# Inverse vector norms on GpSimd: one power per four gathered pairs in place of seven

## The chip, the cores and the metric
The kernel runs on one core of a Trainium2 chip. The metric is the device time of one execution in microseconds (us).

## The reference
Two graph layers over 100,000 nodes (160 features: 64 scalars and 32 vectors of 3) and 25,000 edges, sorted by `dst`. Layer 0, cut to what matters here:

```
rhat = edge_attr / norm(edge_attr, axis=-1, keepdims=True)      # edge_attr: 25000 x 3
sh1  = sqrt(3) * rhat
w    = relu(edge_feature @ W_fc1) @ W_fc2
xs, xv = (x_s @ W_nl0)[dst], (x_v @ W_nl1)[dst]                 # gathered by dst
tp   = products of w, xs, xv and sh1 (scalar, dot, outer, cross)
agg  = segment_sum(tp, src, 100000) / 32                        # scattered by src
x    = layernorm(x + gated(agg @ W_out + x @ W_skip))
```

Layer 1 has the same form with `edge_attr_4` and no norm, gathers by `src` and sums by `dst`. The norm of the edge vectors is used in layer 0 alone.

## The kernel before
The kernel has four stages in a row: edges of layer 0, nodes of layer 0, edges of layer 1, nodes of layer 1. Edges are padded to 25,088 and come in 98 pairs of two tiles of 128 edges; two pairs make a quad, so there are 49 quads. Each engine has its own program, written out by hand, and semaphores tie them together.

In an edge stage one pair goes this way. GpSimd gathers two tiles of rows from DRAM (`gather`, line 467, one indirect DMA a tile) into one of 40 slots of `arena`. TensorE computes the hidden layer and turns the rows (`features`, lines 691 to 694), then multiplies (658, 659); ScalarE copies out of PSUM (807 to 835); VectorE makes the products with the unit vectors (`products`, 986 to 999); TensorE makes the messages (702 to 705) and adds up rows of equal key within a quad (681); ScalarE copies each half quad into `arena` (`accumulated`, 823, one of 17 slots); GpSimd adds a quad's four tiles into the table `sums` in DRAM with four indirect DMAs (`scatter`, line 480).

The table of layer 0 must be zero before the first scatter. SyncE fills it with 32 DMAs (`zero_part`, line 337), at most three in flight, between the loads of hidden inputs (347) and key rows (352). The second table (layer 1) is filled by 88 smaller DMAs of the same line, each two released by a landed scatter of layer 0 (`zero_after`).

GpSimd's order in layer 0 is set by the loop at the end of `pool_edges` and by `gather`: 56 pairs are gathered ahead, then come scatter of quad 0, one pair's gather, scatter of quad 1, one pair's gather and so on; from quad 43 on there is nothing left to gather. A scatter waits until the four of the quad before it have landed (`L.scattered`), the first for the zero fills. A gather waits for the gather seven pairs back and, from pair 40 on, for its slot.

VectorE puts the squared norms of all edges into `vec_n` at the start. The power -0.5 of them is taken on GpSimd (line 459, into `vec_r`), 14 tiles (7 pairs) at a time, ahead of the gather of each seventh pair. VectorE turns `vec_r` into unit vectors (970) when its `products` reach each seventh pair.

Of the kernel before, what the change touches and what calls it, by code (L numbers as in the profile page):

```python
# [25 lines left out]
PAIRS = -(-N_EDGES // (2 * TILE))  # L26
# [18 lines left out]
FIRST_ZERO1, ZERO1_PER_QUAD = 44, 2  # L45
HID_SLOTS, KEY_SLOTS, GATHERS = 7, 4, 7
GOT_SLOTS, ACC_SLOTS = 40, 17
NORM_PAIRS = 7
WARM_PRODUCTS = 5


# [53 lines left out]
def build_gnn(nc, t_in, out):  # L105
# [11 lines left out]
    with ctx:  # L117
# [127 lines left out]
        def filled(k, total, slots, n):  # L245

            return k * len(range(n % slots, total, slots)) + n // slots + 1
# [204 lines left out]
        def pool_edges(pool, L):  # L452
            gp = nc.gpsimd

            def gather(n):
                b, g = n % GOT_SLOTS, n % GATHERS
                if L.k == 0 and n % NORM_PAIRS == 0:
                    tiles = slice(2 * n, 2 * (n + NORM_PAIRS))
                    gp.tensor_tensor(vec_r[:, tiles], vec_n[:, tiles], minus_half[:, tiles], ALU.pow).then_inc(s_vec_r, 1)
                if n >= GATHERS:  # L460
                    pool.wait_ge(gathered[g], 32 * filled(L.k, PAIRS, GATHERS, n - GATHERS))
                if n >= GOT_SLOTS:
                    pool.wait_ge(L.features_up, n - GOT_SLOTS + 1)
                    if L.k == 1:
                        pool.wait_ge(L.geo_ready, n - GOT_SLOTS + 1)
                for a in range(2):
                    gp.indirect_dma_start(  # L467
                        L.got[b][:, a, :], None, L.rows, bass.IndirectOffsetOnAxis(ap=L.gather_key[:, 2 * n + a:2 * n + a + 1], axis=0)
                    ).then_inc(gathered[g], 16)

            def scatter(q):
                pool.wait_ge(L.acc_ready, 2 * q + 2)
                pool.wait_ge(L.sidx_ready, q + 1)
                if q >= 1:
                    pool.wait_ge(L.scattered, 64 * q)
                else:
                    for n, zeroed in enumerate(s_zeroed[L.k]):
                        pool.wait_ge(zeroed, 16 * len(range(n, ZERO_DMAS[L.k], len(s_zeroed[L.k]))))
                for pos, tile in enumerate(ACC_ORDER):
                    gp.indirect_dma_start(  # L480
                        L.sums, bass.IndirectOffsetOnAxis(ap=L.sidx[:, 4 * q + tile:4 * q + tile + 1], axis=0),
                        L.acc[q % ACC_SLOTS][:, pos, :], None, compute_op=ALU.add,
                    ).then_inc(L.scattered, 16)

            done = 0
            for q in range(QUADS):
                while done < min(PAIRS, L.gathers_ahead + L.gathers_per_quad * q):
                    gather(done)
                    done += 1
                scatter(q)  # L490
# [431 lines left out]
        def dve_edges(dve, L):  # L922
# [13 lines left out]
            def geometry(n):  # L936
                return unit[:, 2 * n:2 * n + 2, :] if L.k == 0 else edge_geo[n % 2][:, :, :]
# [26 lines left out]
            def products(t):  # L964
                g = geometry(t)
                if L.k == 0 and t % NORM_PAIRS == 0:
                    tiles, many = slice(2 * t, 2 * (t + NORM_PAIRS)), 2 * NORM_PAIRS
                    dve.wait_ge(s_vec_r, t // NORM_PAIRS + 1)
                    for lo, n in ((0, 3), (3, 2)):
                        last = v.tensor_tensor(unit[:, tiles, lo:lo + n], vec[:, tiles, 0:n],  # L970
                                               vec_r[:, tiles].unsqueeze(2).to_broadcast((P, many, n)), ALU.mult)
                    last.then_inc(s_unit, 1)
                    dve.wait_ge(s_unit, t // NORM_PAIRS + 1)
                if L.k == 1:
# [260 lines left out]
```

## Time and profile before

| what | value |
|---|---|
| median of 3 runs | 2740.9 us (2739.83 to 2741.15) |
| profiled execution, its own time | 2738.34 us |
| span of the profiled execution | 2736.5 us |
| busy in the span: TensorE, VectorE, ScalarE, GpSimd | 87%, 78%, 63%, 80% |
| the power of the norms, line 459 | 14 instructions, median 2775 ns |
| first and last scatter of layer 0 issued | 252.6 us, 828.6 us |
| nodes of layer 0 begin | 832.1 us |

In the rows below PE is TensorE, PEld its weight loads, DVE VectorE, ACT ScalarE, POOL GpSimd, SP SyncE and SPq its DMA queue. Times count from the start of the span. A row of the timeline has start, duration, engine, line, operation, output<-input, and in brackets the idle time of the engine before it and what ended it. For an indirect DMA on POOL the duration is that of issuing it, not of the transfer.

### The profile page before, as it was taken

The numbers are of one execution on the slowest core, as the hardware profiler recorded it, in microseconds if no ns is written. First come the engines' busy times: TensorE is split into PE (matmuls) and PEld (weight loads), VectorE is DVE, ScalarE is ACT, GpSimd is POOL, SyncE is SP. The second block draws the span as 40 slices with busy tenths as digits, with TensorE's granted clock in tenths as the row PEclk, the third lists the DMA queues.
The fourth block names the chain that finished last, engine by engine and source line by source line (L and its number), as shares of the span: only waits on it lengthen the run. The fifth ranks groups of instructions, "written<-read, shape, count | busy, mean of one in ns | idle before, by whom it ended". The sixth has DMA issues, their size and how long they took to land. (4 is left out here: it accounts for less than half of the span.)

```text
span 2736.5 us, 59958 instructions
## 1 busy us (share of the span) xinstructions
PE 2374.3 (87%) x17856; PEld 2248.5 (82%) x17856; DVE 2129.3 (78%) x9263; ACT 1711.6 (63%) x3891; POOL 2198.9 (80%) x2335
## 2 busy tenths in 40 slices
PE   5989999866638999999987888888885999999997
PEld 5889999866537999999987888887884888888886
DVE  5767788744316999999996666666662999999998
ACT  3444555422216999999984444444441999999998
POOL 7842777877767999999996888888885888988987
PEclk9999999988778999999998999999997999999999
DMA  9997787866968999999974544454446899999994
GB/s 359 412 414 254 179 219 221 210 151 123 277 145 263 353 351 350 350 350 352 351 268 88 76 73 73 73 76 73 72 68 190 285 320 316 320 317 316 317 321 168
DMA packets 301618, 649.41 MB, mean 237 GB/s; under 512 B 40560, under 2 KB 112240, under 8 KB 293104
## 3 DMA queue, kind: packets, MB, share of 16 engines
q1 hardware_dynamic: 224912, 576.91, 60.0%
q0 software_dynamic: 75264, 67.79, 17.5%
q8 instruction: 146, 2.39, 0.4%
q14 instruction: 176, 1.44, 0.2%
q10 hardware_dynamic: 1120, 0.88, 0.1%
HBM read 338.00 MB, written 307.42 MB: 236 GB/s over the span
## 5 line engine op out<-in xcount | busy, mean ns | idle before, releaser
L480 POOL DMA_INDIRECT sums<-arena,sidx x392 | 638.6, 1629 | 278.8 <-issue 188.4
L771 PE MATMUL wide<-w_skip_s,same 128*128 128x96 f32 (+1 forms) x3136 | 588.5, 269 | 49.2 <-DVE arena L1125 49.0
L772 PE MATMUL wide<-w_skip_v,same 128*128 128x96 f32 x3136 | 627.2, 282 | 0.0
L891 ACT ACTIVATE arena<-arena,node_shift,node_rstd 128x160 f32<-128x160 f32 x1372 | 603.2, 508 | 13.5 <-POOL node_shift L615 8.5
L771 PEld LDWEIGHTS wide<-w_skip_s,same 128*128 128x128 f32 x3136 | 484.5, 191 | 89.3 <-issue 88.8
L772 PEld LDWEIGHTS wide<-w_skip_v,same 128*128 128x128 f32 x3136 | 476.1, 192 | 0.0
L500 POOL TENSOR_TENSOR node_rstd<-node_varp,minus_half 128x4 f32<-128x4 f32 x392 | 398.0, 1015 | 82.4 <-ACT node_varp L858 50.8
L807 ACT ACTIVATE wx<-wide 128x896 f32<-128x896 f32 (+1 forms) x196 | 164.3, 838 | 389.3 <-PE wide L659 389.3
L876 ACT ACTIVATE same<-wide 128x1024 f32<-128x1024 f32 x392 | 393.8, 1005 | 11.6 <-PE wide L750 11.6
L1038 DVE BATCH_NORM_STATS2 node_stats<-arena 128x6 f32<-128x160 f32 x1568 | 389.5, 308 | 0.1
L749 PE MATMUL wide<-ident,arena 128*128 128x128 f32 x1568 | 364.4, 273 | 3.4 <-DMA arena<-in_x_rows 2.5
L750 PE MATMUL wide<-ident,arena 128*128 128x128 f32 x1568 | 364.3, 273 | 0.0
L681 PE MATMUL wide<-msg,same 128*128 128x192 f32 (+1 forms) x1960 | 326.7, 313 | 3.1 <-DVE msg L1022 2.0
L691 PE MATMUL wide<-hid,w_fc 128*128 128x128 f32 x784 | 134.6, 297 | 217.5 <-issue 155.4
L691 PEld LDWEIGHTS wide<-hid,w_fc 128*128 128x128 f32 x784 | 113.9, 202 | 236.7 <-issue 215.6
L681 PEld LDWEIGHTS wide<-msg,same 128*128 128x128 f32 x1960 | 294.2, 190 | 4.2 <-DVE msg L1022 2.6
L515 POOL TENSOR_TENSOR arena<-arena 128x640 f32<-128x640 f32 x196 | 280.6, 1432 | 13.7 <-ACT arena L869 13.3
L1114 DVE SCALAR_TENSOR_TENSOR wide<-wide,by_cos,arena 128x160 f32<-128x160 f32 x784 | 242.8, 378 | 52.2 <-POOL by_cos L586 49.4
L658 PE MATMUL wide<-w_fc_in_s,hsT 128*128 128x288 f32 (+1 forms) x784 | 261.7, 416 | 4.5 <-ACT xvT L835 4.5
L467 POOL DMA_INDIRECT arena<-in_x_rows,dst_cols x196 | 206.7, 1055 | 58.1 <-issue 57.5
L467 POOL DMA_INDIRECT arena<-x_rows,src_cols x196 | 198.0, 1010 | 63.6 <-issue 57.9
L609 POOL TENSOR_TENSOR arena<-arena,by_sin 128x640 f32<-128x640 f32 x196 | 245.6, 1253 | 3.9
(114 smaller groups left out, 5303.9 us busy)
## 6 DMA issues: line engine op xcount, KB each, us to landing
sums<-zeros SPq DMA_DIRECT2D x32, 2376.0 KB, 22.6
arena<-sums SPq DMA_DIRECT2D x196, 384.0 KB, 5.8
sums<-zeros SPq DMA_DIRECT2D x88, 724.5 KB
arena<-in_x_rows SPq DMA_DIRECT2D x196, 322.0 KB, 5.4
x_rows<-arena SPq DMA_DIRECT2D x196, 322.0 KB, 4.7
arena<-x_rows SPq DMA_DIRECT2D x196, 322.0 KB, 4.5
arena<-sums SPq DMA_DIRECT2D x196, 322.0 KB, 4.9
out_rows<-arena SPq DMA_DIRECT2D x196, 320.0 KB, 3.6
```

What stands on the lines that cost most here:

```text
L467: gp.indirect_dma_start(L.got[b][:, a, :], None, L.rows, bass.IndirectOffsetOnAxis(ap=L.gather_key[:, 2 * n + a:2 * n + a + 1], axis=0)).t ...
L480: gp.indirect_dma_start(L.sums, bass.IndirectOffsetOnAxis(ap=L.sidx[:, 4 * q + tile:4 * q + tile + 1], axis=0), L.acc[q % ACC_SLOTS][:, po ...
L500: nc.gpsimd.tensor_tensor(node_rstd[b][:, :], node_varp[b][:, :], minus_half[:, 0:J], ALU.pow).then_inc(L.rstd_ready, 1)
L515: gp.tensor_tensor(node_y[b][:, :, :], node_y[b][:, :, :], L.x[b16][:, :, 0:D], ALU.add).then_inc(L.y_ready, 1)
L681: last = mm(C[:, pos, :], same[:, at:at + TILE], msg[:, a, :], start=a == tile, stop=a == 3)
L749: nc.tensor.transpose(xt[:, j * P:(j + 1) * P], x[:, j, 0:P], ident[:, :])
L750: last = nc.tensor.transpose(xt[:, (J + j) * P:(J + j + 1) * P], x[:, j, D - P:D], ident[:, :])
L771: mm(o[:, j, 0:so], xT[:, j * P:(j + 1) * P], ws[:, 0:so], start=not summed, stop=not summed)
L772: last = mm(o[:, j, so:so + V3], xT[:, (J + j) * P:(J + j + 1) * P], wv[:, :], start=not summed, stop=not summed or j % 2 == 1)
L876: f(node_xT[b][:, :], xt_psum[b][:, 0:XT], ACT.Copy).then_inc(L.xt_ready, 1)
L891: last = f(res[:, j, :], y[:, j, :], ACT.Identity, bias=node_shift[b][:, j:j + 1], scale=node_rstd[b][:, j:j + 1])
L1038: last = nc.vector.bn_stats(node_stats[:, j, :], node_y[t.slot(Y_RING)][:, j, :])
```

## The change
There are still 14 powers of 14 tiles each. The k-th was taken ahead of the gather of pair 7k; it is now taken ahead of the gather of pair 4k, for the tiles of pairs 7k to 7k + 6.

```
-NORM_PAIRS = 7
+NORM_PAIRS, NORM_EVERY = 7, 4
...
             def gather(n):
                 b, g = n % GOT_SLOTS, n % GATHERS
-                if L.k == 0 and n % NORM_PAIRS == 0:
-                    tiles = slice(2 * n, 2 * (n + NORM_PAIRS))
+                if L.k == 0 and n % NORM_EVERY == 0 and n // NORM_EVERY * NORM_PAIRS < PAIRS:
+                    first = n // NORM_EVERY * NORM_PAIRS
+                    tiles = slice(2 * first, 2 * (first + NORM_PAIRS))
                     gp.tensor_tensor(vec_r[:, tiles], vec_n[:, tiles], minus_half[:, tiles], ALU.pow).then_inc(s_vec_r, 1)
```

The lines of the changed kernel are one higher from there on. In its order only GpSimd's instructions stand differently. At the start of GpSimd's program the constants are followed by the first power and the first gathers (`arena<-in_x_rows,dst_cols`, one tile each). Before:

```order
L627 AFFINE_SELECT ident<-ident 128x128
L629 AFFINE_SELECT earlier<-earlier 128x128
L632 CAST spare<-spare_i 128x4
L459 TENSOR_TENSOR vec_r<-vec_n,minus_half 128x14
L467 DMA arena<-in_x_rows,dst_cols 128x161 x14
L459 TENSOR_TENSOR vec_r<-vec_n,minus_half 128x14
```

and with the change:

```order
L628 AFFINE_SELECT ident<-ident 128x128
L630 AFFINE_SELECT earlier<-earlier 128x128
L633 CAST spare<-spare_i 128x4
L460 TENSOR_TENSOR vec_r<-vec_n,minus_half 128x14
L468 DMA arena<-in_x_rows,dst_cols 128x161 x8
L460 TENSOR_TENSOR vec_r<-vec_n,minus_half 128x14
```

A power now follows each 8 gathers (4 pairs), where it followed each 14. At the end of the gathers ahead, on GpSimd, the scatters begin (`sums<-arena,sidx`). Before:

```order
L459 TENSOR_TENSOR vec_r<-vec_n,minus_half 128x14
L467 DMA arena<-in_x_rows,dst_cols 128x161 x14
L480 DMA sums<-arena,sidx 101376x192 x4
L459 TENSOR_TENSOR vec_r<-vec_n,minus_half 128x14
L467 DMA arena<-in_x_rows,dst_cols 128x161 x2
L480 DMA sums<-arena,sidx 101376x192 x4
```

and with the change:

```order
L460 TENSOR_TENSOR vec_r<-vec_n,minus_half 128x14
L468 DMA arena<-in_x_rows,dst_cols 128x161 x8
L481 DMA sums<-arena,sidx 101376x192 x4
L468 DMA arena<-in_x_rows,dst_cols 128x161 x2
L481 DMA sums<-arena,sidx 101376x192 x4
```

Six of the powers stood behind the scatters of quads 0, 7, 14, 21, 28 and 35; all 14 now stand ahead of the first scatter, and the rest of the order is the same.

## Rows read from the trace of the kernel before

**Rows 1.** Busy time by stretch: engines' busy us (instructions), clock, DMA share, GB/s.
```profile
core 0: us, PE busy (x) PEld busy (x) DVE busy (x) ACT busy (x) POOL busy (x), PEclk, DMA share, GB/s
100.00:180.00 80.00, 68.35 (x458) 63.70 (x457) 51.16 (x188) 32.87 (x73) 61.55 (x56) 0.98 1.02 412
252.00:400.00 148.00, 148.00 (x1046) 142.87 (x1046) 118.84 (x433) 75.75 (x167) 115.51 (x75) 1.00 0.72 177
```
**Rows 2.** Timeline of TensorE at the end of the scatters of layer 0.
```profile
832.20 1.19 PE L727 MATMUL wide<-earlier,ident 128*128 128x512 f32 x1 [42.31 <-DMA sums<-arena,sidx]
```
**Rows 3.** Instructions of line 823, up to 252.5 us and from 252 us on.
```profile
L823 ACT ACTIVATE arena<-wide x30: 490/491/492, 48.7 to 250.5; 128x384 f32<-128x384 f32 x30
...
L823 ACT ACTIVATE arena<-wide x68: 490/491/495, 257.5 to 784.4; 128x384 f32<-128x384 f32 x68
```
**Rows 4.** Waits of GpSimd, 250 to 800 us: total us, times, longest.
```profile
POOL sums L480 <- DMA sums<-arena,sidx: 50.6, 16, 7.3
```
**Rows 5.** Timeline of GpSimd, gathers ahead and the first scatter.
```profile
154.83 0.95 POOL L467 DMA_INDIRECT arena<-in_x_rows,dst_cols  x1 [0.30 <-issue]
...
158.60 1.16 POOL L467 DMA_INDIRECT arena<-in_x_rows,dst_cols  x1 [0.18 <-issue]
...
174.82 1.04 POOL L467 DMA_INDIRECT arena<-in_x_rows,dst_cols  x1 [0.30 <-issue]
176.16 0.95 POOL L467 DMA_INDIRECT arena<-in_x_rows,dst_cols  x1 [0.30 <-issue]
252.56 1.67 POOL L480 DMA_INDIRECT sums<-arena,sidx  x1 [75.45 <-issue]
```
**Rows 6.** Instructions of line 337 up to 252 us, the zero fills.
```profile
L337 SPq DMA_DIRECT2D sums<-zeros x32: 561/562/1297, 9.8 to 230.1; - x32
...
DMA to landing us min/median/max: 10.4/22.6/24.3
```
**Rows 7.** Line 459 from 252 us on, and GpSimd's timeline around quads with a power.
```profile
L459 POOL TENSOR_TENSOR vec_r<-vec_n,minus_half x6: 3194/3205/3275, 259.9 to 680.9; 128x14 f32<-128x14 f32 x6
...
265.97 1.62 POOL L480 DMA_INDIRECT sums<-arena,sidx  x1 [0.30 <-issue]
...
428.60 1.55 POOL L480 DMA_INDIRECT sums<-arena,sidx  x1 [0.30 <-issue]
429.60 3.21 POOL L459 TENSOR_TENSOR vec_r<-vec_n,minus_half 128x14 f32<-128x14 f32 x1
...
436.01 1.63 POOL L480 DMA_INDIRECT sums<-arena,sidx  x1 [0.30 <-issue]
...
673.85 1.88 POOL L480 DMA_INDIRECT sums<-arena,sidx  x1 [0.30 <-issue]
...
689.46 1.63 POOL L480 DMA_INDIRECT sums<-arena,sidx  x1 [2.85 <-issue]
```
**Rows 8.** Line 467 up to 252 us: its instructions, and who waited for them.
```profile
L467 POOL DMA_INDIRECT arena<-in_x_rows,dst_cols x112: 942/957/2041, 10.6 to 176.2; - x112
...
  PE wide L691: 1.1, 1
```
**Rows 9.** GpSimd's timeline around quads without a power; from 765 us on without gathers.
```profile
294.02 1.56 POOL L480 DMA_INDIRECT sums<-arena,sidx  x1 [0.30 <-issue]
...
298.56 1.85 POOL L480 DMA_INDIRECT sums<-arena,sidx  x1 [0.30 <-issue]
...
316.96 1.55 POOL L480 DMA_INDIRECT sums<-arena,sidx  x1 [0.30 <-issue]
...
325.94 1.69 POOL L480 DMA_INDIRECT sums<-arena,sidx  x1 [3.71 <-DMA sums<-arena,sidx]
...
759.64 1.62 POOL L480 DMA_INDIRECT sums<-arena,sidx  x1 [0.30 <-issue]
...
769.54 1.55 POOL L480 DMA_INDIRECT sums<-arena,sidx  x1 [2.70 <-DMA sums<-arena,sidx]
```

## Prediction
> **What bounds the kernel now.** I read the stages first, then the waits of GpSimd, then its timeline, because the change touches that engine alone.
>
> The stretch from 252.56 us to 832 us scatters the sums of layer 0. TensorE is busy throughout 252 to 400 us and the sixteen DMA engines have a share of 0.72 there [rows 1], so by the table TensorE looks like the limit. The end of the stretch says otherwise: before the node phase TensorE stands idle for 42.31 us until the last scatter has landed [rows 2]. ScalarE had copied 30 halves, which is 15 finished quads, by 250.5 us, before the first scatter was issued, and it made its last copy at 784.4 us [rows 3]; the last quad is scattered some 40 us after that. Compute runs ahead of the scatters from the first to the last quad. What sets the end is GpSimd's own loop: four scatters, two gathers, now and then a power, then a wait until the four scatters have landed. The waits for landings add up to 50.6 us in 16 places [rows 4]; where such a wait shows, an instruction that sat ahead of it on GpSimd costs nothing, and where none shows, it costs all of its issue time. That is the whole question here.
>
> Ahead of that stretch GpSimd isn't the limit. It issues its last lead-in gather at 176.16 us and then stands still for 75.45 us until 252.56 us [rows 5]. The profile calls that idle time "issue"; by the code, the first scatter waits for the 32 zero fills of the layer-0 sums. SyncE issues the last of these at 230.1 us and one takes a median of 22.6 us to land [rows 6], together 252.7 us, which is where the first scatter starts. Those fills run with the DMA engines full (share 1.02, 412 GB/s, between 100 and 180 us [rows 1]). So the start is set by DMA, the end by GpSimd's chain.
>
> **The change, part by part.** There are 14 powers before and after, of the same shape. Before, eight stand in the lead-in (pairs 0 to 49) and six between scatters, behind quads 0, 7, 14, 21, 28 and 35 [rows 7]. After, all 14 stand ahead of the first scatter, each behind eight gathers.
>
> 1. *Six powers more in the lead-in.* From one gather to the next across a power takes 158.60 - 154.83 = 3.77 us; without one 176.16 - 174.82 = 1.34 us [rows 5]. A power there costs 2.43 us, six of them 14.6 us. The last gather then starts at about 191 us, still 62 us ahead of 252.56 us. On the path: nothing, and the cover is the zero fills; without it all 14.6 us would count.
>
> 2. *Later gathers.* Six pairs' gathers slip behind 176 us, toward the last fills. The bytes that must move before 252.56 us are the same, and the DMA engines are full, so time that the gathers leave free earlier goes to the fills. I take 0. The bound: the 12 gathers that slip carry 12 x 82.4 KB = 0.99 MB (128 rows of 161 floats each), at 412 GB/s [rows 1] 2.4 us, if none of it is won back earlier; as much to the other side. TensorE waited for these gathers once, for 1.1 us, at the very first one [rows 8], which does not move. From the fourth pair on a gather comes up to 14.6 us later, while compute does one pair in about 7.0 us (30 halves, one a pair, 29 steps in 201.8 us [rows 3]) and the gathers come at about 3.3 us a pair (8 x 1.34 + 2.43 us for four), so they stay ahead and the distance grows.
>
> 3. *The powers are ready earlier.* Power k now stands ahead of pair 4k and is first read at pair 7k on VectorE, so no wait appears; VectorE's order is untouched.
>
> 4. *Six powers fewer between scatters.* This is the term that counts. From the first scatter of quad 0 to that of quad 42 (the quads that still have gathers) it takes 759.64 - 252.56 = 507.08 us. The six quads with a power take from first scatter to first scatter 13.41, 13.36, 13.41, 13.47, 12.72 and 15.61 us (first and last of the six [rows 7, 5]), 81.98 us, a mean of 13.66. The other 36 take 425.10 us, 11.81 each. The difference is 1.85 us, and six of them make **11.1 us**. It is less than the power's 3.2 us [rows 7], for two reasons. The record of the power starts 1.00 us after that of the last scatter: from the last scatter to the next quad it takes 436.01 - 428.60 = 7.41 us with a power, and 298.56 - 294.02 = 4.54 us in a quad with neither power nor wait, a difference of 2.87 us. And in other quads the landing is late anyway: 325.94 - 316.96 = 8.98 us without a power [rows 9]. Behind quad 35, 2.85 us of waiting follow even the power [rows 7]; there its removal gives back nothing.
> What the power hid comes next: the landing of the four scatters. Without gathers behind it the wait for it is 2.70 us [rows 9], about what two gathers take.
> The bounds of this term: all six on the path, 6 x 2.87 = 17.2 us gained; all six replaced by a gap as long as the longest just shown, 6 x (8.98 - 7.41) = 9.4 us lost. I take the mean over the 36 quads, since fast and slow landings both occur there in the proportion that the six places will meet.
> The Trainium skill ("DMA: Bandwidth & Descriptors", Anatomy of one DMA) puts one such DMA at 2.0 us plus its bytes over 436 GB/s. For a scatter of 128 rows of 768 B that would be about 2.2 us by estimate, done before two gathers are issued, so the sum would be 17.2 us; the 2.70 us of rows 9 is near it, the gap of 8.98 us and the 50.6 us of rows 4 are not.
>
> 5. *What follows.* The node phase starts on the last landing and holds no fixed moment; it and layer 1 shift as a whole. Cost 0.
>
> The sum: 0 + 0 + 0 - 11.1 + 0 = -11.1 us. The profiled execution took 2738.34 us (span 2736.5 us), which would become 2727.2 us. The runs shown have a median 2.6 us above it, 2740.9 us, so the time to expect is **2729.8 us**, 0.4% less.
>
> **The rivals.**
> A. *The power was wholly on the path.* The long landings come from fills of the second table that fall into the same quad; if they happen to miss the six places, all 2.87 us come back each: 2740.9 - 17.2 = 2723.7 us. For it: in five of the six quads nothing is waited for behind the power. Against: quad 35, and the 16 waits of rows 4.
> B. *The wait takes the power's place.* Landings are late by about the power's length in most of the six places, and only two give back 1.85 us each: 2740.9 - 3.7 = 2737.2 us. For it: quad 35 and the 8.98 us gap. Against: 36 quads without a power are 1.85 us shorter on average.
> C. *Slower.* SyncE starts a fill of the second table when a scatter has landed; when the quads come closer together, the fills fall on the tail of the next quad's scatters. The place is the wait ahead of a quad's first scatter; the price 9.4 us if each of the six gaps becomes 8.98 us: 2750.3 us. It decides from the point at which these six quads take over 13.66 us on average. Against: the fills are the same work as before, and with a DMA share of 0.72 [rows 1] there are gaps for them.
> That the powers do not move is excluded by the order of the instructions.
>
> **How the numbers follow.** The forecast has 0.62 (its own range 2726 to 2734 us, the landing term by a third either way), A 0.14, B 0.20, C 0.04. The range that holds 8 in 10 reaches from A's 2723 us to just past B, 2738 us; it also covers the 2.4 us of step 2. A measurement of this kernel tells some 0.2% (5.5 us) from no change. Faster than 2735.4 us are the forecast, A and a little of B: 0.77. Within 0.2% is most of B: 0.19. Slower by more is C: 0.04.
>
> **What would show it.** Right: 14 powers before the first scatter, the last lead-in gather near 191 us, the first scatter within 2 us of 252.6 us, and quads 0, 7, ..., 35 at about 11.8 us. The stretch from the first scatter to the last one's issue, 576 us now, is about 11 us shorter, the waits for landings grow from 50.6 us by 5 to 8 us, and the node phase takes as long as before. Wrong: a first scatter that moved by more than 3 us (step 2), a stretch that kept its length with waits grown by 17 us (B), or TensorE's 42.31 us wait gone, which would say that compute had become the limit.

## The result, and the profile after

| | before | changed |
|---|---|---|
| median (14 runs each) | 2741.08 us | 2733.98 us |
| range | 2734.43 to 2744.28 us | 2726.72 to 2742.03 us |
| span of the profiled execution | 2736.5 us | 2730.4 us |

The ratio of the two is 0.998, 95% interval 0.997 to 0.9989: 5.5 us less, between 3 and 8 us. (The two medians lie 7.1 us apart, inside that interval; the text goes by the ratio.) The forecast was 11.1 us less. The sign was right, and the median lies in the stated range, 4.2 us above the time named; but the gain is about half of what was forecast, and by the interval no more than three quarters of it.

Rows of GpSimd's timeline of the changed kernel; they answer to [rows 5]:

```profile
193.27 1.38 POOL L468 DMA_INDIRECT arena<-in_x_rows,dst_cols  x1 [0.30 <-issue]
252.89 1.66 POOL L481 DMA_INDIRECT sums<-arena,sidx  x1 [58.24 <-issue]
...
821.80 1.55 POOL L481 DMA_INDIRECT sums<-arena,sidx  x1 [0.30 <-issue]
```

The last lead-in gather starts 17.1 us later than before (191 us was foreseen), and the first scatter starts within 0.4 us of 252.56 us. The last scatter of layer 0 is issued at 821.80 us, where it was 828.6 us: 6.8 us of the 11.1 us.

The waits of GpSimd and the powers, after (total us, times, longest; and instruction row), beside [rows 4] and [rows 7]:

```profile
POOL sums L481 <- DMA sums<-arena,sidx: 61.8, 20, 7.4
...
L460 POOL TENSOR_TENSOR vec_r<-vec_n,minus_half x14: 2620/2676/2821, 7.8 to 181.1; 128x14 f32<-128x14 f32 x14
```

All 14 powers stand ahead of the first scatter. The waits for landings grew by 11.2 us, not by 5 to 8 us. Taken quad by quad from the timelines, by the idle time ahead of each first scatter whatever the row names as its end, they grew by 9.6 us up to quad 21 and by 1.7 us from there to quad 42. The three powers that stood ahead of quad 21 took 3 x 3.2 = 9.6 us: there waiting took the whole of their place. TensorE's wait for the last landing is as long as in [rows 2]:

```profile
825.50 4.84 PE L728 MATMUL wide<-earlier,ident 128*128 128x512 f32 x7 [42.48 <-DMA sums<-arena,sidx]
```

Where did the rest go? The first scatter of each quad tells it. The table shows the start (us) of the first scatter of a quad in the profiled executions of all kernels of this study, and of the very last scatter.

| kernel | quad 0 | 5 | 12 | 21 | 28 | 42 | last scatter |
|---|---|---|---|---|---|---|---|
| before | 252.56 | 311.31 | 398.59 | 509.80 | 590.66 | 759.64 | 828.56 |
| changed | 252.89 | 311.07 | 399.10 | 509.80 | 588.01 | 751.53 | 821.80 |
| e1, early powers moved | 253.00 | 309.65 | 398.99 | 509.15 | 591.25 | 762.49 | 833.43 |
| e2, late powers moved | 252.61 | 311.99 | 398.63 | 509.61 | 583.87 | 751.27 | 820.42 |
| e5, 8 more early | 252.65 | 313.31 | 403.20 | 509.62 | 590.91 | 755.03 | 826.33 |
| e6, 8 more late | 252.69 | 310.70 | 398.68 | 509.95 | 591.60 | 766.45 | 836.06 |
| e7, fills one pair later | 252.38 | 309.62 | 397.76 | 510.60 | 591.30 | 759.44 | 830.17 |
| v1, fills spread | 252.61 | 309.24 | 397.53 | 512.63 | 595.96 | 759.58 | 829.03 |
| v2, late fills to layer 1 | 252.42 | 310.02 | 398.43 | 509.46 | 586.08 | 747.07 | 815.85 |
| v2b, the same, powers as before | 252.43 | 311.11 | 398.24 | 509.13 | 586.37 | 746.46 | 815.43 |
| e10, TensorE slower | 253.13 | 308.05 | 395.94 | 515.91 | 603.72 | 767.75 | 837.31 |
| e3, fills out, before | 252.41 | 309.97 | 392.04 | 497.12 | 574.48 | 726.82 | 795.56 |
| e4, fills out, changed | 252.90 | 307.25 | 391.46 | 495.78 | 574.74 | 725.65 | 794.55 |
| e11, fills out, TensorE slower | 253.02 | 309.42 | 386.71 | 485.48 | 563.15 | 716.14 | 784.41 |

Quad 4 of the changed kernel starts 2.77 us early (295.79 for 298.56 us), as it should with the first power gone. At quad 5 all but 0.24 us of that is lost again, and quad 21 starts at 509.80 us in both kernels, although three powers are gone ahead of it. Behind quad 21 the gain appears: 2.6 us at quad 28, 8.1 us at quad 42.

The six quads that lost a power did become shorter, from 81.98 to 71.60 us, 10.4 us in all and near step 4's 11.1 us. It is the other quads that gave it back: up to quad 21 the three with a power gone are 4.67 us shorter, and the eighteen others 4.34 us longer.

SyncE's queue shows what stays put. Quad 15 of the changed kernel, from 435.83 us on (the kernel before has the same fills at 436.88 and 440.67 us):

```profile
436.80 0.34 SPq L352 DMA_DIRECT2D krow<-in_src_rows  x1
437.18 0.91 SPq L337 DMA_DIRECT2D sums<-zeros  x2
438.13 2.86 SPq L347 DMA_DIRECT2D hid<-in_hidden_in  x2
441.04 1.90 SPq L337 DMA_DIRECT2D sums<-zeros  x2
```

These loads wait for slots that compute frees, and the fills stand between them in SyncE's order. TensorE is busy without a break there, so loads and fills come at its pace, a load of key rows every 12.47 us, 0.3 to 0.4 us apart in the two traces. Four fills of 724.5 KB are issued into this quad, and its scatters land late: the next quad starts at 451.36 us in both kernels. Its first row, before and then changed:

```profile
451.36 1.94 POOL L480 DMA_INDIRECT sums<-arena,sidx  x1 [5.21 <-ACT arena L823]
```

```profile
451.36 1.62 POOL L481 DMA_INDIRECT sums<-arena,sidx  x1 [5.19 <-DMA sums<-arena,sidx]
```

The first row names ScalarE, whose copies for that quad were done some 175 us earlier; both waits are for the landing.

What changes near quad 21 shows in SyncE's own waits for a landed scatter (changed kernel, 300 to 500 us and 500 to 700 us):

```profile
SPq L337 <- DMA sums<-arena,sidx: 2.4, 2, 1.3
...
SPq L337 <- DMA sums<-arena,sidx: 22.0, 8, 5.7
```

By about quad 20 the fills have caught up with the scatters: they go out at 509.02 and 519.86 us, 0.8 us ahead of the first scatters of quads 21 and 22, each as soon as the quad before has landed. SyncE's later loads stand behind them, and TensorE, busy for all of 400 to 510 us, is busy for 67 of the 90 us after that. From there on compute follows the scatters and has no pace of its own at which to hold them.

### The profile page after: what moved, and what is told of

It is laid out like the page before. It is cut to its first block and busy times, and to the rows that moved or that the text cites. A ratio compares the mean times of both kernels' runs of the same rounds, so it can differ in the third digit from the quotient of the medians.

```text
span 2730.4 us, 59958 instructions
## 1 busy us (share of the span) xinstructions
PE 2378.1 (87%) x17856; PEld 2253.1 (83%) x17856; DVE 2131.4 (78%) x9263; ACT 1711.8 (63%) x3891; POOL 2195.9 (80%) x2335
## 5 line engine op out<-in xcount | busy, mean ns | idle before, releaser
L516 POOL TENSOR_TENSOR arena<-arena 128x640 f32<-128x640 f32 x196 | 280.6, 1432 | 13.9 <-ACT arena L870 13.5
## 6 DMA issues: line engine op xcount, KB each, us to landing
sums<-zeros SPq DMA_DIRECT2D x88, 724.5 KB
```

## The experiments

**Which of the six powers was worth anything: e1 and e2.** The k-th power stands ahead of the k-th pair of a list. Of the kernel before:

```
+POWER_AT = (0, 4, 8, 12, 16, 20, 24, 28, 32, 36, 40, 77, 84, 91)      # e1
+POWER_AT = (0, 4, 8, 12, 16, 20, 24, 28, 32, 36, 40, 56, 63, 70)      # e2
-                if L.k == 0 and n % NORM_PAIRS == 0:
-                    tiles = slice(2 * n, 2 * (n + NORM_PAIRS))
+                if L.k == 0 and n in POWER_AT:
+                    first = NORM_PAIRS * POWER_AT.index(n)
+                    tiles = slice(2 * first, 2 * (first + NORM_PAIRS))
```

Expected of e1: 

> The kernel before with its powers at pairs 0, 4, ..., 40, 77, 84, 91: three of the six powers leave the scatter loop, those behind quads 0, 7 and 14; those behind quads 21, 28 and 35 stay. Theory 1 (held by the fills): while TensorE is busy without a break (up to about quad 21) the fills of the second table are issued at TensorE's pace, at the same moments whatever the scatters do, and the landings wait for them; so quads 5 to 21 start at the moments of the kernel before within 1 us, and the time is that of before within 2 us. Theory 2 (each power is worth the same): half of the change's 6.8 us, so quad 21 starts about 3.4 us early and the time falls by 3.4 us.

Expected of e2: 

> The kernel before with its powers at pairs 0, 4, ..., 40, 56, 63, 70: the powers behind quads 0, 7 and 14 stay, those behind 21, 28 and 35 leave the loop. Theory 1 (held by the fills up to quad 21, free behind it): the whole gain of the change, last scatter 6 to 9 us earlier. Theory 2 (each power is worth the same): 3.4 us.

Measured: e1 2739.18 us, ratio 1.0003 (0.9993 to 1.0012), no gain. e2 2733.65 us, ratio 0.9987 (0.9976 to 0.9998), 3.6 us less (0.5 to 6.6), with its last scatter 8.1 us early. Quad 21 starts at 509.15 and 509.61 us. Three powers moved out of the first half give nothing; the three of the second half give a gain that the intervals don't tell from the whole change's. e1's interval leaves out the 3.4 us of the equal-worth theory; e2's does not. The last scatter of e1's profiled execution comes 4.9 us later than before, with no difference in its times: one execution tells the late quads to some microseconds only.

**The same with a larger dose: e5 and e6.** Eight powers more, in the changed kernel:

```
+EXTRA_AT = (57, 59, 61, 63, 65, 67, 69, 71)      # e5; e6: (80, 82, 84, 86, 88, 90, 92, 94)
+                if L.k == 0 and n in EXTRA_AT:
+                    e = 2 * NORM_PAIRS * EXTRA_AT.index(n)
+                    gp.tensor_tensor(extra_r[:, e:e + 2 * NORM_PAIRS], vec_n[:, 0:2 * NORM_PAIRS], minus_half[:, 0:2 * NORM_PAIRS], ALU.pow)
```

Expected of e5: 

> The changed kernel with 8 more powers of the same shape, whose results nobody reads, behind quads 1, 3, ..., 15. Theory 1: the fills hold the scatters there anyway, so most of 8 x 2.87 = 23 us is hidden: quad 22 starts under 6 us later than in the changed kernel. Theory 2 (a power costs its gap difference less a fixed share for late landings, 1.85 us): quad 22 starts 15 us later, and the time is 15 us longer.

Expected of e6: 

> The changed kernel with 8 more powers of the same shape, whose results nobody reads, behind quads 24, 26, ..., 38. Theory 1: here compute follows the scatters, nothing holds them, and the time grows by 13 to 23 us. Theory 2: 15 us, as for the eight behind quads 1 to 15.

Measured: e5 2732.46 us, ratio 0.9973 (0.9961 to 0.9985), no slower than the changed kernel, which has eight powers fewer. e6 2747.88 us, ratio 1.0032 (1.0021 to 1.0043), 14 us above it, 1.8 us a power. The instruction rows of the added powers, e5 and then e6:

```profile
L465 POOL TENSOR_TENSOR extra_r<-vec_n,minus_half x8: 3202/3244/3307, 270.2 to 445.9; 128x14 f32<-128x14 f32 x8
```

```profile
L465 POOL TENSOR_TENSOR extra_r<-vec_n,minus_half x8: 3197/3210/3297, 548.8 to 727.7; 128x14 f32<-128x14 f32 x8
```

The same instruction with the same duration costs nothing in one place and 1.8 us in the other. In e5 quad 12 is 4.1 us late (403.20 us), and quad 21 is at 509.62 us again:

```profile
509.62 1.71 POOL L486 DMA_INDIRECT sums<-arena,sidx  x1 [2.00 <-DMA sums<-arena,sidx]
```

The chain is held from the front, not pushed from behind. The last scatter of e5's profiled execution is 4.5 us later than the changed kernel's, all of it behind quad 21, where the two programs are the same, while e5's times are no longer. The equal-worth theory falls with e5 and e6: the same eight powers cost nothing early and 14 us late.

**What holds the scatters: e3 and e4.** The fills of the second table leave the stretch (e3 from the kernel before, e4 from the changed one):

```
-                if L.k == 0 and n >= FIRST_ZERO1:
-                    quads = (n - FIRST_ZERO1) * 3 // 5
-                    if zeroed1 < quads:
-                        zero_after(sp, zeroed1)
-                        zeroed1 += 1
-            if L.k == 0:
-                for q in range(zeroed1, QUADS):
-                    zero_after(sp, q)
...
             sync_nodes(sp, nodes[0])
+            for q in range(QUADS):
+                zero_after(sp, q)
```

Expected of e3: 

> The kernel before with all 88 fills of the second table issued after the nodes of layer 0, out of the scatter stretch; they cost time of their own there, so its total says nothing and only its stretch counts, beside that of the next run. Theory 1 (the fills hold the scatters): quads without a power come down to 10.2 to 10.8 us, those with one to about 13.2 us, and quad 21 starts near 481 us, not at 509.8. Rival (other loads that go at TensorE's pace hold them, the key rows of 256 KB a quad): quad 21 stays near 509 us.

Expected of e4: 

> The changed kernel with the fills moved in the same way. Theory 1: nothing hides a power any more, so its last scatter is 6 x 2.87 = 17 us ahead of that of the run before this one (14 to 19 us), and the two totals differ by as much. Rival (a power costs 1.2 us wherever it stands, as the change measured): 7 us.

Measured: e3 2866.22 us, e4 2861.71 us; ratios to the kernel before 1.0466 (1.0446 to 1.0485) and 1.0448 (1.0426 to 1.0469), 5 us apart, with intervals that overlap. Both expectations missed. Quad 21 starts 12.7 us early in e3, at 497.12 us, not at 481 us; and the two stretches end 1.0 us apart, not 17 us. Their last scatters, e3 and then e4:

```profile
795.56 1.55 POOL L474 DMA_INDIRECT sums<-arena,sidx  x1 [0.30 <-issue]
```

```profile
794.55 1.55 POOL L475 DMA_INDIRECT sums<-arena,sidx  x1 [0.30 <-issue]
```

So the fills cost the stretch some 27 to 33 us, but they are not alone in hiding the powers, or something else takes their place. SyncE's queue of e4 and GpSimd's timeline in quad 13 show what is left:

```profile
411.95 0.33 SPq L352 DMA_DIRECT2D krow<-in_src_rows  x1
412.33 3.28 SPq L347 DMA_DIRECT2D hid<-in_hidden_in  x4
```

```profile
403.89 1.62 POOL L475 DMA_INDIRECT sums<-arena,sidx  x1 [1.29 <-DMA sums<-arena,sidx]
...
416.40 1.62 POOL L475 DMA_INDIRECT sums<-arena,sidx  x1 [1.49 <-DMA sums<-arena,sidx]
```

In quads 10 to 15 of e4 the load of key rows comes 7.7 to 8.1 us behind the first scatter, just as the last scatter goes out, and each of them takes 12.1 to 12.6 us. That is TensorE's 12.47 us, so the next load meets the next quad at the same place. But quad 16 meets its load at 8.1 us too and takes 10.24 us, and quad 17, whose load comes at 10.3 us, takes 11.6 us. So the place of the load alone doesn't decide how long a quad takes, and that the loads hold these quads is likely, not shown.

**Is it TensorE's pace: e10 and e11.** The two hidden products of each pair are done twice, with and without the fills:

```
-                for a in range(2):
+                for a in (0, 1, 0, 1) if L.k == 0 else (0, 1):
                     mm(pH[:, a * TILE:(a + 1) * TILE], fc1[L.k][:, a, :], L.hid[t % HID_SLOTS][:, :], start=True, stop=True)
```

Expected of e10: 

> The changed kernel with the two hidden products of each pair of layer 0 done twice on TensorE (the same values again), some 0.3 to 0.5 us a pair, 0.6 to 1 us a quad. Compute is 14 quads ahead of the scatters at quad 5, so by the semaphores no scatter waits for it. Theory 1, widened after the runs without fills (whatever SyncE loads or fills at TensorE's pace holds the landings, so up to about quad 21 the scatters keep TensorE's pace): quads 5 to 21 take 0.6 to 1 us longer each, and quad 21 starts 8 to 16 us after 509.8 us, with nothing changed on GpSimd. Rival (the scatters go at their own pace and the late landings are chance): quad 21 starts at 509.8 us within 2 us.

Expected of e11: 

> The changed kernel with the fills of the second table out of the stretch and the hidden products done twice. TensorE then takes 13.36 us a quad in place of 12.47, as in the run with the products doubled. Theory 1, widened (without the fills the loads of key rows and hidden inputs, issued at TensorE's pace, hold the landings): the quads that have the key rows' load 6 to 8 us behind their first scatter take 13.2 to 13.5 us in place of 12.1 to 12.5 us, and quad 16 starts 5 us or more after the 441.25 us of the run without fills. Rival (without fills the scatters go at their own pace): quad 16 starts within 2 us of 441.25 us.

Measured of e10: 2748.58 us, ratio 1.0044 (1.0029 to 1.0058), some 15 us above the changed kernel by the medians and 17 us by the ratios. ScalarE's copies give compute's pace, e10 and then the changed kernel:

```profile
L824 ACT ACTIVATE arena<-wide x41: 490/490/492, 252.1 to 519.3; 128x384 f32<-128x384 f32 x41
```

```profile
L824 ACT ACTIVATE arena<-wide x43: 490/492/497, 257.8 to 519.6; 128x384 f32<-128x384 f32 x43
```

Two copies make a quad: 2 x 267.2 / 40 = 13.36 us, and 2 x 261.8 / 42 = 12.47 us. The scatters of e10 take (515.91 - 407.96) / 8 = 13.49 us a quad from quad 13 to 21; those of the changed kernel take (509.80 - 410.26) / 8 = 12.44 us. No scatter waits for compute by its semaphores, and the chain of these eight quads, in one execution each, still takes TensorE's pace. Up to quad 11 it did not (quad 12 starts 3 us earlier than in the changed kernel), so quad 21 is late by 6.1 us, under the 8 to 16 us expected.

e11 went against both expectations. Quad 16, which was at 441.25 us in e4, starts here:

```profile
431.03 1.69 POOL L475 DMA_INDIRECT sums<-arena,sidx  x1 [0.30 <-issue]
```

Ten us earlier with a slower TensorE, 11.13 us a quad from quad 0 on (one execution, 2852.83 us). The theory in its widened form, that the loads alone hold the scatters at whatever pace TensorE has, falls. What fits all four traces is narrower, was formed after this run and was not tested by another: a quad whose landing meets SyncE's transfers takes longer, and the chain is held where the quads so lengthened reach TensorE's time for a quad. With the fills, quads 5 to 20 of the changed kernel take 10.5 to 15.5 us, 12.4 us on average; quads 12 to 20 of e10 take 12.0 to 14.0 us. With loads alone, quads 10 to 15 of e4 took 12.1 to 12.6 us, enough for 12.47 us; in e11 none up to quad 21 took over 12 us against 13.36 us, and the chain slipped past the loads.

**Moving the fills: e7, v1, v2 and v2b.** Each is the changed kernel with another plan for the fills; v2b has the powers of the kernel before.

```
-FIRST_ZERO1, ZERO1_PER_QUAD = 44, 2
+FIRST_ZERO1, ZERO1_PER_QUAD = 45, 2      # e7
...
-                    quads = (n - FIRST_ZERO1) * 3 // 5      # v1, LANDED_FROM = 78
+                    quads = (min(n, LANDED_FROM) - FIRST_ZERO1) // 2 + max(n - LANDED_FROM, 0)
                     if zeroed1 < quads:
-                        zero_after(sp, zeroed1)
+                        zero_after(sp, zeroed1, max(zeroed1 + 1, n - 61))      # the third: landed quads to wait for
...
-                    if zeroed1 < quads:      # v2, v2b: EARLY, LATE_FROM, LATE_PER_PAIR = 62, 4, 4
+                    if zeroed1 < min(quads, EARLY // ZERO1_PER_QUAD):
...
+                if L.k == 1 and n >= LATE_FROM:
+                    for i in range(LATE_PER_PAIR * (n - LATE_FROM), min(LATE_PER_PAIR * (n - LATE_FROM + 1), ZERO_DMAS[1] - EARLY)):
+                        zero_part(sp, 1, EARLY + i)
```

Expected of e7: 

> The changed kernel with the fills of the second table starting one pair of edges later (45 in place of 44), 6.2 us at TensorE's pace. Theory 1: the moments that the scatters are held at move with the fills, and quad 21 starts about 6 us later than 509.8 us, unless it is held by less; the time grows by 0 to 6 us. Rival (held by the key rows and hidden inputs, which do not move): quad 21 starts at 509.8 us within 1 us.

Expected of v1: 

> The changed kernel with its fills spread otherwise: two fills per two pairs (one quad) up to pair 78, in place of 1.2 times as many, so no quad gets four; then two at each landing of a scatter, at the head of the next quad, to the end. Theory 1: the three quads of 15 us in the first half (5, 10, 15) come down to about 12 us and the late ones (25, 36, 37) to 11 us; quad 21 starts 5 to 12 us early and the last scatter 10 to 25 us; the time is 2712 to 2724 us. Rival (the landings are late for another reason than the fills): no change beside the changed kernel.

Expected of v2: 

> The changed kernel with the last 26 of the 88 fills of the second table issued in the first pairs of layer 1, four a pair from pair 4 on. Theory 1 (the fills and the loads hold the landings): quads 16 to 43 are rid of the fills, quad 42 starts 15 to 25 us ahead of the changed kernel's 751.5 us, while quad 5 to about 15 stay at their moments; layer 1 starts scattering some 20 us late and makes that up; the time is 2712 to 2725 us. Rival (fills in the late quads are hidden): no gain, and 10 us or more lost in layer 1.

Expected of v2b: 

> As the run before this one, with the powers where the kernel before has them. Theory 1: where a power is worth 1.8 to 2.9 us behind quads 28 and 35 and little behind the others, it is 3 to 8 us slower than the run before this one. Rival (a power of this loop is hidden everywhere once the fills are gone, as in the two runs without fills): within 2 us of it.

e7: 2738.05 us, ratio 1.0 (0.9989 to 1.0012). Quad 21 starts at 510.60 us, as the rival said. That doesn't speak against the fills: the first of them came at 300.80 us beside 300.14 us, since the loads of several pairs go out in one burst there, so they hadn't moved by a pair's time. What did move are the quads into which four fills fall, 8, 13 and 18 in place of 5, 10 and 15. Quad 18, with fills at 474.25 and 477.90 us, takes 15.58 us, where it took 11.69 us, and the next quad waits for its landing:

```profile
488.08 1.82 POOL L481 DMA_INDIRECT sums<-arena,sidx  x1 [5.56 <-DMA sums<-arena,sidx]
```

Quad 15 takes 12.85 us, where it took 15.53 us. So which quad is long follows the fills, and when the chain arrives at quad 21 does not. Behind quad 21 the change's gain is gone, with all powers where the change put them: by the ratios e7 is 5.5 us slower than the changed kernel (their intervals touch), and its last scatter comes at 830.17 us. The gain of the second half hangs on where the fills fall as well.

v1: 2739.36 us, ratio 1.0004 (0.9995 to 1.0014), a miss. Up to quad 19 the quads with four fills are gone (quad 15 takes 13.5 us in place of 15.5), but the others became longer (quads 7 to 9 take 12.3 to 12.5 us, where they took 11.1 to 12.3), and quad 21 is at 512.63 us. Spread otherwise, the same transfers hold the chain at the same pace. Quads 20, 25, 29 and 33, with four or more fills each, take 15 us.

v2: 2750.31 us, ratio 1.0045 (1.0029 to 1.006). Beside the changed kernel the stretch of layer 0 ends 6.0 us early, where over 15 us were expected. The expectation had the place of these 26 fills wrong. They are those that SyncE issues behind its last pair, from quad 35 on, and quads 16 to 35 keep theirs. In the changed kernel twelve of them go out between 677.3 and 694.9 us, behind the two of quad 35, and quads 36 and 37 take 16.82 and 14.02 us (11.0 and 10.4 us in v2):

```profile
L337 SPq DMA_DIRECT2D sums<-zeros x14: 319/1264/1387, 673.9 to 694.9; - x14
...
709.34 1.62 POOL L481 DMA_INDIRECT sums<-arena,sidx  x1 [4.02 <-DMA sums<-arena,sidx]
```

Beside this burst part of the change's own gain went: the changed kernel is 11.3 us ahead at quad 37 (695.32 for 706.61 us), and quad 37, which took 10.17 us before, gives 3.9 us back. In v2 layer 1 loses more than layer 0 gains: its first scatter waits for the fills.

```profile
1494.55 1.63 POOL L482 DMA_INDIRECT sums<-arena,sidx  x1 [43.05 <-DMA sums<-zeros]
```

In the changed kernel it starts at 1470.92 us. The delay of some 24 us was not made up. v2b: 2755.24 us, ratio 1.0068 (1.0055 to 1.0081), 4.9 us above v2, in the band expected; but the stretches of the two profiled executions end 0.4 us apart, so those two traces don't show where it lies.

None of these four beat the changed kernel.

## Why the prediction was half right

- *Step 1 (lead-in)*: right in what counts. The cover named, the zero fills, holds: the last gather came 17.1 us later, not 14.6 us, and that cost at most 0.33 us.
- *Steps 2 and 3*: right within 0.4 us; no new wait for a gather or a power came up.
- *Step 4 (six powers fewer between scatters)* failed in its size: 11.1 us were named, 5.5 us (3 to 8) measured, 6.8 us at the last scatter of the trace. The step took the mean over 36 quads and applied it to six places as if each were drawn from one lot, and it held the other quads fixed. The six quads themselves came out near it (10.4 us shorter). What failed is the premise ahead of it, that an instruction costs its time where no wait shows behind it, and that what a quad saves the chain keeps. Behind quads 0, 7 and 14 a power was worth 0 (e1, e5), although nothing was waited for behind it in the trace: the saved time was taken back one to four quads later. Behind quads 21, 28 and 35 it was worth 1.2 us each by e2's ratio, 1.8 us by e6's eight, and 2.7 us in the traces of e2 and of the change. Three times the step's 1.85 us would be 5.5 us, the measured gain, but with figures so far apart, and with e7's gain gone, that agreement may be luck.
- *The time named* lay 4.2 us off, with the median 0.02 us inside the forecast's own range of 2726 to 2734 us. That it lay inside says nothing for step 4.
- *The rule of the Trainium skill weighed there* ("DMA: Bandwidth & Descriptors", Anatomy of one DMA), 2.0 us and the bytes over 436 GB/s, would have given 17.2 us by estimate. The traces come near its 2.2 us where no fill or load goes out late in the quad (2.7 us behind quads 45 to 47), and show waits up to 7.3 us beside fills (quad 36 of the kernel before).
- *"Compute runs ahead, so TensorE doesn't bound"* was read from the semaphores and is true of them. It missed that SyncE's loads and fills go at TensorE's pace and that landings come late beside them. From quad 12 to 21 the scatters keep that pace (e10), while TensorE is some 15 quads ahead. That they meet in the DMA engines is inferred: no row shows the queueing itself.
- *Rival B* (a late landing takes the power's place) is what happened in the first half, by another way than it named: not at the six places but at the next quads that meet fills. *A* (2.87 us each) didn't happen as a whole, though in the traces of the second half a power is worth nearly that. *C*'s price didn't come, but its mechanism did in places: quad 4 of the changed kernel starts earlier, meets fills 4.3 us in, and takes 15.28 us in place of 12.75 us.
- *The signs to look for* caught it: the waits grew by 11.2 us, beyond the 5 to 8 us foreseen.

What stays open: without the fills the change was worth no more than with them (5 us by the medians, 1.0 us in the traces), though most quads of the second half showed no long wait. So the runs show where a power was worth nothing, and that long quads follow the fills, but not that taking the fills away gives the forecast gain. Keeping step with the key-row loads would fit quads 10 to 15 of e4; for the rest of e3 and e4, and for the late part of any one execution, the traces scatter by some microseconds and settle nothing. That the loads of hidden inputs and key rows alone did it was not tried by taking them away.

## What to carry to other kernels

A saving on a serial chain is worth its time only where nothing pins the chain further on, and a wait needn't stand right behind the instruction to take its place: compare the absolute start of the same step at several places in two traces, and see whether it returns to the same moment. An engine that is many steps ahead by its semaphores can still set the pace, through transfers that it releases and beside which the chain's own land late. It needn't: without fills a slower TensorE held nothing (e11). Adding the suspected cost several times over in one half and then in the other (e5, e6) told this more clearly here than taking it away once (e1, e2).

## What the runs showed of the hardware

- The landing of four indirect adds of 128 rows of 768 B took 2.7 us behind the issue of the last one where neither fills nor loads went out (quads 45 to 47), and the next quad came 9.6 us behind the end of issuing, its two gathers among them, when fills had been issued meanwhile (quad 36 of the changed kernel).
- Without fills the stretch was shorter with a slower TensorE, in one execution each: the last scatter came at 784.41 us with 13.36 us a quad on TensorE (e11), and at 794.55 us with 12.47 us (e4).
- The power on 128 x 14 elements took 2.62 to 2.84 us between gathers and 3.2 to 3.3 us between scatters. Its record starts 1.0 us behind that of the scatter ahead of it, inside that scatter's 1.55 us, and a quad with it and without a wait was 2.87 us longer than one without both.
